# The fourth gathered product moved ahead of the last dense part in the third edge loop

### What does this kernel compute?

```python
def _hconv(x, src, dst, ew, w1, b1, w2, b2, g, b):
    h = jax.nn.relu(x @ w1 + b1)
    msg = ew[:, None] * h[src]
    agg = jax.ops.segment_sum(msg, dst, num_segments=x.shape[0])
    h = agg @ w2 + b2
    return jax.nn.relu(_bn(h, g, b))
N, C = 6250, 256
```

### What was edited?

In the third loop alone (`not builds`), the product of visit 3 stands between dense parts 2 and 3 on TensorE, and its transposes behind dense part 3. ScalarE copies that product before the dense one, and VectorE adds it before the dense one; so the counts of `s_added` that the dense sum and the next trip's first dense part wait for are one higher. The queue of loads on SyncE and the gathers on GpSimd are as they were.

```diff
@@ Dense.multiply
             if not isinstance(s, int) or s > 0:
-                pe.wait_ge(self.s_added, 5 * s)
+                pe.wait_ge(self.s_added, 5 * s + (1 if self.reuses else 0))
@@ block.vector
                 of_tile(tiles, 1, work.vector, dve, 2)
-                d.add(dve, i, min(5 * i + 3, 5 * HYBRID_TRIPS) if isinstance(i, int) else 5 * i + 3)
+                if not builds:
+                    gathers(i, g.add, dve, i, 3, 5 * i + 3)
+                of_dense = 5 * i + (3 if builds else 4)
+                d.add(dve, i, min(of_dense, 5 * HYBRID_TRIPS) if isinstance(i, int) else of_dense)
                 if more and weighted and builds:
                     d.make_hot(dve, i + 1, 3)
-                gathers(i, g.add, dve, i, 3, 5 * i + 4)
+                if builds:
+                    gathers(i, g.add, dve, i, 3, 5 * i + 4)
@@ block.scalar
                 of_tile(tiles, 1, work.scalar, act, 0)
+                if not builds:
+                    gathers(i, g.copy_total, act, i, 3)
                 d.copy_by_slot(act, i)
                 of_tile(tiles, 0, work.scalar, act, 3)
                 of_tile(tiles, 1, work.scalar, act, 1)
                 if more and builds:
                     d.copy_block(act, i + 1, 0)
-                gathers(i, g.copy_total, act, i, 3)
+                if builds:
+                    gathers(i, g.copy_total, act, i, 3)
@@ block.tensor
                 of_tile(tiles, 1, work.tensor, pe, 0)
+                if not builds:
+                    gathers(i, g.multiply, pe, i, 3)
                 d.multiply(pe, i, 3)
+                if not builds:
+                    gathers(i, g.turn_total, pe, i, 3)
                 of_tile(tiles, 1, work.tensor, pe, 1)
...
                 else:
-                    gathers(i, g.multiply, pe, i, 3)
+                    if builds:
+                        gathers(i, g.multiply, pe, i, 3)
                     d.turn(pe, i)
-                gathers(i, g.turn_total, pe, i, 3)
+                if builds:
+                    gathers(i, g.turn_total, pe, i, 3)
```

### Where does the old version spend its time?

One profiled execution on the slowest core, in us unless ns is written; L12 is line 12 of the kernel. 1 busy time (PEld: TensorE's weight loads), 2 busy tenths in 40 slices (PEclk: granted clock), 3 DMA queues, 4 the chain that ended last, 5 costly groups with the idle time before them and its releaser, 6 DMA issues. The chain is left out here.

```text
span 6024.4 us, 89048 instructions
## 1 busy us (share of the span) xinstructions
PE 5060.0 (84%) x26464; PEld 3681.1 (61%) x26465; DVE 2931.2 (49%) x5704; ACT 1135.8 (19%) x2472; POOL 3118.2 (52%) x2809
## 2 busy tenths in 40 slices
PE   0479999999877859999999999579999999547997
PEld 0357777777644747777777777356666666245664
DVE  9544444444477556666666665421111111565443
ACT  0232222222222121212121211310000000511221
POOL 4137777777211226666666664056767675002554
PEclk9789999999999879999999999789999999657999
DMA  2223333333300134344343433155555554332334
GB/s 93 72 84 107 112 110 109 109 111 110 99 6 11 44 113 135 125 129 132 122 134 119 136 116 112 48 164 173 178 183 177 174 185 143 103 129 64 59 57 88
DMA packets 375195, 673.79 MB, mean 112 GB/s; under 512 B 127955, under 2 KB 270275, under 8 KB 371548
## 3 DMA queue, kind: packets, MB, share of 16 engines
q0 software_dynamic: 137952, 348.57, 21.4%
q1 hardware_dynamic: 223068, 311.61, 15.4%
q10 hardware_dynamic: 14112, 12.85, 0.6%
HBM read 512.54 MB, written 166.63 MB: 113 GB/s over the span
## 5 line engine op out<-in xcount | busy, mean ns | idle before, releaser
L614 POOL DMA_INDIRECT e_rows<-table,e_edge x2400 | 2655.4, 1106 | 1483.0 <-issue 725.0
L837 PE MATMUL e_dense<-wide,x 128*120 128x256 f32 x7644 | 1713.2, 381 | 0.9 <-ACT x L801 0.9
L837 PEld LDWEIGHTS e_dense<-wide,x 128*120 128x120 f32 x7644 | 1377.7, 183 | 274.9 <-issue 40.9
L668 PE MATMUL e_total<-e_rows,e_hot 128*64 128x256 f32 x4800 | 1158.6, 397 | 112.7 <-DMA e_rows<-table,e_edge 106.9
L668 PEld LDWEIGHTS e_total<-e_rows,e_hot 128*64 128x64 f32 x4800 | 659.5, 143 | 538.2 <-issue 146.8
L647 DVE TENSOR_TENSOR wide<-wide,e_total 128x128 f32 x300 | 86.6, 289 | 1764.5 <-PE e_total L676 1743.6
L822 PE MATMUL e_bank<-x 128*128 128x98 bf16 x4680 | 442.0, 232 | 146.1 <-DVE e_heavy L784 88.9
L822 PEld LDWEIGHTS e_bank<-x 128*128 128x128 bf16 x4680 | 384.9, 159 | 173.7 <-issue 101.7
L801 ACT ACTIVATE x<-e_bank 128x490 f32<-128x490 f32 x624 | 339.9, 597 | 306.0 <-PE e_bank L822 303.1
L655 ACT ACTIVATE e_by_node<-e_total 64x256 f32<-64x256 f32 x300 | 113.2, 377 | 1455.9 <-PE e_total L668 1455.6
L778 DVE TENSOR_TENSOR x<-code_id,e_code 128x1470 bf16<-128x1470 bf16 x208 | 350.3, 1684 | 0.0
(11 more groups left out here) (419 smaller groups left out, 5626.1 us busy)
## 6 DMA issues: line engine op xcount, KB each, us to landing
adjacency_blocks<-x SPq DMA_DIRECT2D x26, 2940.0 KB, 9.1
x<-adjacency_blocks SPq DMA_DIRECT2D x78, 720.0 KB, 4.5
e_rows<-table,e_edge POOLq DMA_INDIRECT x2400
x<-adjacency_blocks SPq DMA_DIRECT2D x26, 780.0 KB, 4.4
table<-wide SPq DMA_DIRECT2D x147, 128.0 KB, 1.7
x<-x_rows SPq DMA_DIRECT2D x14, 896.0 KB, 11.1
x<-in_x_in SPq DMA_DIRECT2D x1, 6272.0 KB, 25.8
normed_rows<-ky_xn SPq DMA_DIRECT2D x49, 128.0 KB, 1.7
```

The source lines that it names most:

```text
L614: nc.gpsimd.indirect_dma_start(out=self.rows[:, j, m, :], out_offset=None, in_=k.table, in_offset=bass.IndirectOffsetOnAxis(ap=self.edge[b ...
L668: last = self.nc.tensor.matmul(self.total[j][0:WINDOW, 0:C], self.hot[:, j, m, :], self.rows[:, j, m, :], start=(m == 0), stop=(m == SUB - 1))
L837: product = self.nc.tensor.matmul(self.out[0:VIRTUAL, 0:C], self.block[:, t, :], self.k.rows[:, t, :], start=(t == 0), stop=(t == TILES - 1))
```

### What were the times without the change?

| quantity | value |
|---|---|
| time, median of 3 runs | 6011.36 us (6005.75 to 6012.63) |
| the profiled execution's own time | 6026.2 us |
| its span | 6024.4 us |
| mean granted TensorE clock, whole span | 0.919 |
| busy in the stretch 4300 to 4500 us, inside the third loop: PE / POOL / DVE / ACT | 188.20 / 140.28 / 36.61 / 11.07 us |
| granted clock and DMA share in that stretch | 0.96, 0.58 |
| load of one block part of 720 KB, issue to landing | 4.5 us |

### What did the forecast say?

The busier of TensorE and GpSimd was to set the third loop's trip, 42 us with 0.7 us allowed; 25 trips times 3.1 us gave 77 us, taken as 72 us, for 5939 us, range 5912 to 5972 us.

### What happened to the run time?

The kernel now needs 0.87% less time.

The changed kernel took 5958.57 us, the median of 4 runs (5954.81 to 5966.12), against 6011.99 us for the kernel before (4 runs, 6005.75 to 6013.78): 53.4 us less, a ratio of 0.9913 with a 95% interval of 0.9901 to 0.9925. Its profiled run took 5954.81 us, with a span of 5953.0 us and a mean granted TensorE clock of 0.925.

What follows compares the result with a forecast made beforehand.

Steps and rivals of the forecast that it cites:

- the slot is free 5.4 us sooner, more than the wait for it: Third loop: the fourth product ahead of the dense part frees its slot some 5.4 us earlier, more than GpSimd's 5.16 us idle.
- Both waits, GpSimd's for the slot and TensorE's for the rows, lie on the path: Third loop: GpSimd waits 90.9 us for a slot, TensorE 88.6 us for rows, each engine held by the other.
- The trip would be 42 us: Third loop after the change: 32 gathers take an estimated 42 us, with 0.7 us allowed for imperfect meshing and edge numbers.
- The trip was 45.1 us: Third loop before the change: 32 gathers take about 45.1 us, from 769 gathers between 3999.3 and 5083.7 us.
- 72 us in place of 77 us, as the last trips have fewer tiles: Third loop's total gain: 25 trips times 3.1 us give 77 us, taken as 72 us for the smaller last trips.
- TensorE and GpSimd are nearly equal behind the change, 40.8 and 41.3 us: Third loop: the busier engine then sets the trip; without waits and slow product TensorE needs 40.8 us, GpSimd 41.3 us.
- The edge numbers, still loaded behind the last block part, may come late: Third loop, strongest way to be slower: late edge numbers cost 5 us a trip, making it 47 us, the kernel 6060 us.
- A slow product after a wait of TensorE is part of what goes: Third loop, one trip: a product starting 2.26 us late takes 5.33 us, not 3.67 us; the 1.66 us is taken off.

### Why was the prediction right, and where its sum was off?

The kernel took 5958.6 us, 53.4 us less than before. The main cause is that the slot with the rows of a trip's fourth product (the fourth visit's slot) comes free earlier, so that GpSimd, which issues the gathers and whose pace sets the loop, no longer stands idle for it: its wait for a slot is 91.2 and 71.4 us in two traces of the kernel before, and 6.1 us in that of the kernel after. With all products left where the change puts them and only the hand-over of that slot put back behind the dense sum's transposes, the kernel took 6050.1 us, with 118.1 us of slot wait. The gain was forecast at 72 us, a third more than was measured.

Point by point:

- *Direction and mechanism: the slot is free 5.4 us sooner, more than the wait for it.* Right. A gather into it now starts 4.9 us after its product's end and without waiting. With the product in the middle of the dense part, 2.7 us later, the time was 5949.0 us, so half of the move was enough.
- *Both waits, GpSimd's for the slot and TensorE's for the rows, lie on the path.* Right for the slot. TensorE's wait for rows mostly stayed, 67.5 us after against 88.6 us before: GpSimd sets the pace now, and TensorE waits for it.
- *The trip would be 42 us: 41.3 us of GpSimd's own pace and 0.7 us for imperfect meshing and late edge numbers.* Right: 1007.5 us for 767 gathers is 42.0 us for 32, of which the two waits left (12.7 and 6.1 us) are 0.8 us.
- *The trip was 45.1 us.* This is the term that was mis-sized. It came from one trace, of a run that took 6026 us where the median was 6011 us. A second trace of the kernel before (6009 us) has 770 gathers from 3999.8 to 5065.1 us, 44.3 us a trip, with 71.1 us of slot wait where the first had 90.9 us. The sum becomes 25 x (44.3 - 42.0) = 57 us, not 77 us.

```profile
L614 POOL DMA_INDIRECT e_rows<-table,e_edge x770: 940/946/1452, 3999.8 to 5065.1; - x193
...
  ACTq L653: 71.1, 46
```

- *72 us in place of 77 us, as the last trips have fewer tiles.* The reason was not tested. What the traces show at the end of the loop is another term: a dense part now stands behind the last gathered product, so from the start of the last gather to the next stage it is 56.1 us after (5007.2 to 5063.35) and 51.5 us before (5083.7 to 5135.23). From the end of the last product it is 46.0 us after and 40.0 us before. With these 4.6 us off, 57 us become 53 us, beside 53.4 us measured. That this fits so closely is in part luck: between the second trace of the kernel before and that of the kernel after, the loop's stretch fell by 49.0 us, and 4.2 us came from the stages ahead of it, which the change leaves as they were (first gather at 3951.85 and 3947.61 us). Why those are shorter was not isolated.
- *TensorE and GpSimd are nearly equal behind the change, 40.8 and 41.3 us.* Half right. GpSimd is the one that sets the trip: with 67 us of dense products left out (busy time) the kernel took only 16 us less. PE is busy 1038.87 of 1115.74 us in the loop after and has room; POOL is busy 790.04 us, but another 251.8 us pass between its gathers with nothing that it waits for, and it has next to none. The Trainium skill, Perfetto Trace Analysis, "Identifying the Most-Contended Engine", says that matmul busy time is no good measure of how close TensorE is to its roofline. The trace agrees in so far as the engine that is busy 93% of the loop is not the one that sets its pace.
- *The edge numbers, still loaded behind the last block part, may come late; at 5 us a trip the change would lose.* They came late, but cost little: 12.7 us in 7 waits, 0.5 us a trip. With their load sent ahead of the block part the wait went to zero and the loop's stretch fell by 10.6 us.
- *A slow product after a wait of TensorE is part of what goes.* Right, but less of it than the 1.66 us of the one trip that was read: the 1600 product records were busy 409.9 and 397.6 us in the two traces before and 376.3 us after, 1.3 and 0.9 us a trip. TensorE stood idle 2.26 us ahead of the product that took 5.33 us, with a granted clock of 0.67 over it, a mean of the 1.2 GHz and 2.4 GHz levels; in the trace after, the six products that followed a wait of 1.0 to 1.6 us all took 3.67 us. The Trainium skill, TensorE: Matmul & The Clock Gate, "Loop structure matters more than you think", warns that a loop with a long DMA wait between its matmuls runs them at the lower clock. The granted clock here agrees, and here a wait of 2.26 us was enough in that trip.

How the gain divides between the earlier hand-over and the clock is settled only in part. A kernel with the new order, but with the fourth visit's slot handed back behind the copy of the dense sum, lets the gather into that slot start about as long ahead of the next trip's first product as before (0.6 against 0.45 us). It took 5983.7 us, 24 us less than the kernel before, with 55.6 us of slot wait, and its products were busy 378.7 us. So some 24 us come with the new order and go along with products at full clock, and the other 25 to 30 us with the hand-over moved from there to the product's own end. The slow products and the slot wait fit together, since gather, product and hand-over form one loop: a product that ends later frees its slot later, and GpSimd spends that time waiting. No run changed the clock alone, so this link is argued and not shown. Why rows arrive 0.7 us sooner in that kernel's trip stays open.

### What carries over to other kernels?

Where two buffers pass between a producer and a consumer, look at the times at which the consumer hands them back, not only at its total work: two uses close together leave the producer idle ahead of them, and a long block of other work between two uses should be shared out. In this loop the producer's pace plus its waits was a better account than the consumer's busy time. Take the size of a wait from more than one trace, or scale it by how far the profiled run lies from the median: here one trace held 20 us more of the wait that the change removes than another of the same kernel.

### What did the runs show of the hardware?

- Two runs of the same program differ by 19.8 us in one wait (91.2 and 71.4 us for the slot), while the gathers' own busy time differs by 3 us.
- A short wait of TensorE often costs more than its length: the product of 8 gathers took 3.64 us after 1.43 us of idle time (granted clock 1.00), 5.33 us after 2.26 us (0.67) and 6.46 us after 3.56 us (0.55). It is not the same each time: of 19 products behind a wait of 2.0 to 2.5 us in one trace, 17 took 4.96 us or more and two took 3.64 us.
- GpSimd issues a gather each 1.25 us (0.95 us busy, 0.30 us between two), and now and then one takes 1.2 to 1.46 us; for 800 gathers that made 785 to 798 us busy and 245 to 255 us between them in all eight traces, while the mean DMA share in the loop went from 0.55 to 0.60 and the rate from 171 to 188 GB/s.
